# Adding the input to the gated product: from VectorE to GpSimd, in an int8-style feed-forward layer with a recurrent gate

**Trace summary.** One profiled execution on the slowest core, in us unless ns is written; L12 is line 12 of the kernel. 1 busy time (PEld: TensorE's weight loads), 2 busy tenths in 40 slices (PEclk: granted clock), 3 DMA queues, 4 the chain that ended last, 5 costly groups with the idle time before them and its releaser, 6 DMA issues.

```text
span 622.2 us, 8623 instructions; the slowest of 8 cores (619.2 to 622.2 us)
## 1 busy us (share of the span) xinstructions
PE 539.9 (87%) x3008; PEld 263.6 (42%) x3008; DVE 489.3 (79%) x534; ACT 376.7 (61%) x334; POOL 63.1 (10%) x89
## 2 busy tenths in 40 slices
PE   0327384599999999999999999999999999999990
PEld 0126353444444444444444444444444444444440
DVE  0677887678888888888888888888888888888653
ACT  0277667766666666666666666666666666666321
POOL 3011110001111111111111111111111111101000
PEclk9985567699999999999999999999999999999996
DMA  8838596146556565556556565555555555533411
GB/s 233 249 135 166 190 282 241 68 89 172 174 173 172 170 170 170 169 170 170 170 169 171 170 183 173 175 176 173 177 174 173 177 172 176 170 101 103 102 67 69
DMA packets 80764, 102.41 MB, mean 165 GB/s; under 512 B 70290, under 2 KB 70354, under 8 KB 70482
## 3 DMA queue, kind: packets, MB, share of 16 engines
q1 hardware_dynamic: 71168, 50.34, 32.7%
q0 software_dynamic: 7136, 50.87, 22.6%
q10 hardware_dynamic: 2418, 0.66, 0.5%
HBM read 52.05 MB, written 33.55 MB: 138 GB/s over the span
## 4 chain that ended last, share of the span: by engine, by line
PE 83%; DVE 8%; DMA 3%; issue 3%; ACT 2%; DVEq 0%; ACTq 0%; POOLq 0%
PE ffnps L506 72%; PE zps L495 4%; DVE wstat L318 4%; PE zps L484 3%; DMA wcrS<-Wcr 3%; PE tps L472 2%; DVE stats L340 1%; DVE wq L329 1%; DVE wT L335 1%; PE ffnps L527 1%; DVE ub L397 0%; ACT zs L235 0%; ACT wq L195 0%; ACT wT L200 0%; DVE wbsB L309 0%
## 5 line engine op out<-in xcount | busy, mean ns | idle before, releaser
L506 PE MATMUL ffnps<-wT,xT 128*128 128x512 f16 x2048 | 456.4, 381 | 0.0
L506 PEld LDWEIGHTS ffnps<-wT,xT 128*128 128x128 f16 x2048 | 199.1, 98 | 239.6 <-issue 5.1
L235 ACT ACTIVATE zs<-zps,stats 128x1024 f16<-128x1024 f32 x64 | 67.8, 1111 | 165.8 <-PE zps L495 165.8
L376 DVE SCALAR_TENSOR_TENSOR y<-ffnps,stats,brep 128x1024 f16<-128x1024 f32 x64 | 82.0, 1281 | 21.3 <-PE ffnps L506 21.2
L340 DVE TENSOR_REDUCE stats<-q 128x1 f32<-128x2048 f32 x32 | 72.9, 2277 | 8.9 <-ACT q L213 8.9
L397 DVE TENSOR_TENSOR ub<-zs,ub 128x2048 f32<-128x2048 f16 x32 | 73.4, 2293 | 3.7 <-DVE zs L394 0.5
L241 ACT ACTIVATE y<-y 128x2048 f16<-128x2048 f16 x32 | 61.1, 1908 | 11.7 <-DVE y L376 11.7
L213 ACT ACTIVATE q<-ub,stats 128x2048 f32<-128x2048 f32 x32 | 64.2, 2005 | 3.0
L220 ACT ACTIVATE xn<-v,stats 128x2048 f16<-128x2048 f16 x32 | 63.6, 1987 | 0.0
L210 ACT ACTIVATE q<-ub 128x2048 f32<-128x2048 f32 x32 | 61.1, 1909 | 0.1
L472 PE MATMUL tps<-ident,wq 128*128 128x128 f16 x256 | 28.1, 298 | 36.9 <-DVE wq L329 36.7
(11 more groups left out here) (64 smaller groups left out, 204.2 us busy)
## 6 DMA issues: line engine op xcount, KB each, us to landing
ub<-u SPq DMA_DIRECT2D x32, 1024.0 KB, 7.1
out<-ub POOLq DMA_DIRECT2D x32, 1024.0 KB, 4.2
stg<-Wff POOLq DMA_DIRECT2D x16, 1024.0 KB, 10.5
wbrS<-Wbr ACTq DMA_DIRECT2D x1, 512.0 KB, 26.8
wcm<-Wcm POOLq DMA_DIRECT2D x2, 256.0 KB, 17.9
xT<-v SPq DMA_TRANSPOSE x32, 4.5
wbsA<-Wbs ACTq DMA_DIRECT2D x1, 64.0 KB, 11.8
wcrS<-Wcr ACTq DMA_DIRECT2D x1, 64.0 KB, 18.1
```

The lines of the kernel that those rows point to most:

```text
L235: scalar.activation(out=zs[:, c % 2, h * 1024:(h + 1) * 1024], in_=zps[:, h * 1024:(h + 1) * 1024], func=ACT.Identity, scale=st(c, XS)).th ...
L376: vector.scalar_tensor_tensor(out=y16[:, c % 2, h * 1024:(h + 1) * 1024], in0=ffnps[:, h * 1024:(h + 1) * 1024], scalar=st(c, XS), in1=bre ...
L506: mm = tensor.matmul(ffnps[:, og * 512:(og + 1) * 512], xT[:, c % NX, t, :], wT[:, t, og * 512:(og + 1) * 512], start=(t == 0), stop=(t == ...
```

**Starting point.**

| what | value |
|---|---|
| median of 3 runs | 622.8 us (621.92 to 623.04) |
| the profiled execution, its own time | 623.77 us |
| its span on the slowest core | 622.2 us |
| TensorE busy, whole span | 539.9 us (87%) |
| VectorE / ScalarE / GpSimd busy, whole span | 489.3 (79%) / 376.7 (61%) / 63.1 us (10%) |
| TensorE busy from 300 to 400 us | 100.00 of 100 us, granted clock 1.00 |
| VectorE busy from 300 to 400 us | 84.80 us |
| scaling to f16 (L362, VectorE), one | 1346 ns |
| xn times drep (L384, VectorE), one | 1216 ns |
| last addition, its start and length | at 612.81 us, 2.29 us |

**Computes.**

```python
xn = layernorm(x)                                   # per row of 2048
# s: recurrent layer, linear, of low rank
state = xn @ W_b_rank @ W_b_state                   # 2048 -> 64 -> 256
state = butterfly(state, A_factors)                 # 8 levels of 2x2
s = state @ W_c_rank @ W_c_model + D_vec * xn       # 256 -> 64 -> 2048
# g: quantized feed-forward layer
x_scale = max(abs(xn), axis=row) / 127;  x_q = clip(round(xn / x_scale))
w_scale = max(abs(W), axis=1) / 127;     w_q = clip(round(W / w_scale))
g = silu((x_q @ w_q.T) * x_scale * w_scale + bias)
out = x + s * g
```

**Patch.** The addition is taken out of the gate on VectorE and put into the store on GpSimd, ahead of the DMA issue. The semaphore that says that the addition is done is now raised by GpSimd. In GpSimd's loop the power of tile c+2 now stands ahead of the store of tile c-1.

```diff
             def zevict(c):
                 if c >= 2:
-                    scalar.wait_ge(d_out, c - 1)
+                    scalar.wait_ge(g_out, c - 1)
...
                 vector.tensor_mul(out=zs[:, c % 2, :], in0=zs[:, c % 2, :],
                                   in1=y16[:, c % 2, :]).then_inc(d_sg, 1)
-                vector.wait_ge(d_sg, c + 1)
-                vector.tensor_add(out=ub[c % NU][:], in0=zs[:, c % 2, :],
-                                  in1=ub[c % NU][:]).then_inc(d_out, 1)
...
             def store(c):
-                gpsimd.wait_ge(d_out, c + 1)
+                gpsimd.wait_ge(d_sg, c + 1)
+                gpsimd.tensor_add(out=ub[c % NU][:], in0=zs[:, c % 2, :],
+                                  in1=ub[c % NU][:]).then_inc(g_out, 1)
+                gpsimd.wait_ge(g_out, c + 1)
                 gpsimd.dma_start(out=out_h[c * 128:(c + 1) * 128, :],
                                  in_=ub[c % NU][:]).then_inc(o_st[c % NU], 16)
...
             for c in range(C):
-                if c >= 1:
-                    store(c - 1)
                 if c + 2 < C:
                     power(c + 2)
+                if c >= 1:
+                    store(c - 1)
             store(C - 1)
```

More of the change, by code:

```diff
@@ L118, in build @@
         d_sg = sem("d_sg")
-        d_out = sem("d_out")
         a_pre = sem("a_pre")
@@ L138, in build @@
         g_pow = sem("g_pow")
+        g_out = sem("g_out")
         block = es.enter_context(nc.Block())
@@ L591, in _ @@
             for c in range(C):
+                if c + 2 < C:
+                    power(c + 2)
                 if c >= 1:
                     store(c - 1)
-                if c + 2 < C:
-                    power(c + 2)
             store(C - 1)
```

**Forecast.** The prediction took the loop from one zs eviction through the late GpSimd addition to the next as the bound: 12.0 us plus 4.4 plus 1.0, 17.4 us a tile; 63 us over 30 tiles plus 2 gave 688 us, range 652 to 725.

**Effect.** Slower: a run takes 7.6% more time than it did.

The changed kernel takes 669.37 us (median of 4 runs, 668.19 to 674.43) where the kernel before took 622.92 us. The ratio is 1.0764, with a 95% interval of 1.0707 to 1.0821: slower by 46 us, though the change took 73 us of work off VectorE.

A forecast was written before the change was run, and what follows sets the result against it.

The forecast's parts named there:

- relieving VectorE brings nothing: Mid-run: the 2.29 us taken off VectorE buy nothing, since TensorE is busy without a gap at 15.35 us a tile.
- the next eviction of zs waits for the late addition and so closes a loop: Eviction, silu, moments, row maximum, power, addition, next eviction: 12.0 us plus the addition, setting the tile above about 3.3 us.
- The addition's length: Addition on GpSimd: 4.4 us, the middle between one stream's 2.2 us and three streams in turn, 6.6 us.
- Interference: On the GpSimd addition: 1.0 us more, because VectorE's scaling (1.35 us) and product (1.22 us) run beside it.
- The sum: Whole kernel: a tile of 17.4 us, 2.1 us more, is 63 us over 30 tiles; with the end, 688 us.
- the predicted loop: From one zs eviction through silu, moments, row maximum, power and addition to the next: 12.0 us plus the addition.
- The tail: End of the run: the last addition, on the path to the end, costs another 2 us.

**Why the prediction was right in time and direction, and wrong in what closes its loop.**

**The main cause.** Moved behind the power, the addition on GpSimd runs just when VectorE scales the tile to f16, and the scaling is held until the addition is over: 4.60 us instead of 1.35. In VectorE's order the next feed-forward eviction stands behind the scaling, and silu, the moments, the row maximum, the power and the next addition follow from that: a ring of 16.36 us a tile, where TensorE had needed 15.35. In the changed kernel a second loop, from the held scaling over its transpose and TensorE's matmuls back to the scaling two tiles on, takes as long: 32.72 us for two tiles. With a third zs buffer and the store behind the transpose, the kernel took 652.82 us with the scaling held, and 625.77 us with it free (the addition waits for it): 27 us of the 46. The scaling's late end also puts the store right beside the transpose, which lands after 6.6 us instead of 4.5; with the store held back until the transpose has landed, the kernel took 654.15 us instead of 669.37, so this is another 15 us. With the addition put ahead of the power, and nothing else changed, the kernel took 625.44 us: the whole loss but 2 us is the place of the addition, not the engine.

**That relieving VectorE brings nothing: right.** With the addition ahead of the power, VectorE was busy 70.76 us of 100 in mid-run instead of 84.80, TensorE 100.00 in both, and the kernel was no faster.

**That the next eviction of zs waits for the late addition and so closes a loop: the step that failed.** The wait is there, and its loop sets the tile when the addition starts later still (18.2 us a tile, 705.18 us, with the addition also waiting for the scaling). But it is not what sets the time of the changed kernel: with a third zs buffer, which takes the wait away, the kernel took 669.79 us. The ring through the held scaling, with the same silu, moments, row maximum, power and addition in it, needs as long. The prediction had followed the buffers only, and not the order of VectorE's instructions behind the one that is held.

**The addition's length, put at 4.4 us from the bounds 2.2 to 6.6: nearly right.** It measured 4.08 us. The Trainium skill, GPSIMD Engine Reference, section 3.1 (Elementwise), gives 4497 ns for an addition of 2048 fp32 elements; here one input is f16, and the rows are 9% shorter.

**Interference, put at 1.0 us on the addition: the wrong engine.** The prediction expected VectorE's scaling and product to slow the addition beside them. The addition lost nothing (4.08 us beside the scaling, 4.11 away from it); VectorE's scaling lost 3.25 us. In the rows shown the addition started first and kept its length, and what it held ended about 1.1 us behind it. The Trainium skill, SBUF — State Buffer, section "SBUF: two separate sides", calls the pair of ports that both engines share an exclusive lock, which whoever starts first has for the whole instruction. The trace agrees: where the addition came first, the scaling ended 1.1 us after it. The other way round, an addition held by VectorE, stands in no row here.

**The sum, 17.4 us a tile and 688 us: a little high, and near in part by luck.** The mean tile was 16.89 us, and 30 tiles at 1.54 us more are 46 us. Two errors met. With the addition's measured 4.08 us and nothing for interference, the predicted loop is 16.3 us, which would give about 653 us, the low end of the range (652 to 725). What brought the kernel to 669 us instead is the store beside the transpose, which the prediction did not have and which adds about half a us a tile in the mean.

**The tail, put at 2 us: right.** From the last addition's start to the end of the span it was 9.4 us before and 11.2 us after, and the kernel with the addition ahead of the power is 0.33% slower (0.19 to 0.46).

The 15 us of the store beside the transpose lie in few tiles. The loop over the transpose and TensorE is as long as the ring, so that what lengthens it shows in the time. In six of the 30 steps between evictions of zs the granted clock was 0.90 or 0.91; each of them has a wait of 1.9 to 2.7 us for a transpose in it, they took 17.75 to 19.47 us, and together they stand 12.8 us above 16.36. The other 24, at 1.00, took 16.0 to 17.1. TensorE's feed-forward matmuls were 9.6 us longer in the changed kernel than with the store behind the transpose (465.5 against 455.9 us). So most of the 15 us goes with the lower clock, and the rest is waiting. What stays open is behind which waits the clock falls: behind waits of 2.07 and 2.13 us it stayed at 1.00.

**What to carry to other kernels.**

Before moving an elementwise operation to GpSimd, look which instruction of VectorE it will lie beside, and what stands behind that one in VectorE's order: an operation that is held passes its delay on to all of them, and its busy time grows in the profile without any work. When two operations share a queue, moving one behind the other also moves it in time; here that was the whole difference between 2 us and 46. And when a buffer's wait looks like the bound, one more buffer is the quick test, for another loop may need just as long.

**What the runs showed of the hardware that was not expected.**

- Beside an addition on GpSimd, VectorE's scaling of an f32 tile to f16 was held (4.60 us for 1.35), and so was its product of two f16 tiles in SBUF (4.20 for 1.22); its eviction with one input in PSUM (1.28) and its reduction of one f32 tile (2.28) ran beside it unhindered. The Trainium skill, SBUF — State Buffer, in the same section, counts operations with two SBUF inputs among those that are held by a GpSimd operation that reads SBUF, and the product's rows agree.
- With a 1 MB store issued some 0.7 us before it, a transpose of 128 x 2048 f16 landed after 6.6 us in the median instead of 4.5, and after 4.3 with the store held back; the store itself took 4.9 instead of 4.2. The row in which SyncE issues the transpose grew with it, from 2.0 to 4.9 us in the median.
- After a wait of 2.12 us for a transpose, 32 feed-forward matmuls took 8.77 us where 7.07 is usual, and the granted clock of that 100 us stretch was 0.97, so part of it ran at the lower of the two levels. From 340.50 to 349.40 us it was 0.81. Not every such wait was followed by that: with the addition behind the scaling, TensorE was idle for 14% of mid-run, up to 2.1 us at once, and the granted clock stayed at 1.00.
